# Spreading the inverse denominators over their heads with split fp32r products instead of fp32 products

## The chip, the cores and the metric

The kernel runs on all 8 cores of one Trainium2 chip. Each core takes 2 of the 16 batches, with its own copy of the weights; the cores do not talk to each other. The metric is the device time of the slowest core, in microseconds (us). A product on TensorE (PE) appears in the profile as a weight load (PEld, LDWEIGHTS) and a MATMUL; VectorE is DVE, ScalarE is ACT, GpSimd is POOL, SyncE is SP.

## The reference

For x of shape 16 x 1024 x 256 in float32 it computes

```
n = layernorm(x)
q, k, v = n @ Wq.T, n @ Wk.T, n @ Wv.T      (16 heads of 16)
q, k = elu(q) + 1, elu(k) + 1
num = q . cumsum(k v^T)     over the positions, causal
den = max(q . cumsum(k), 1e-6)               one number per position and head
x = x + layernorm((num / den) @ Wo.T)
x = x + layernorm(ffn(layernorm(x)))         ffn: 256 -> 1024 -> 256, ternary weights, gelu, layernorm
```

The change concerns the division by den: den has one value for a token and a head, num has 16 values for a token and a head, so the inverse of den has to be spread over the 16 rows of its head.

## The kernel before

Tiles are 128 tokens, 16 tiles on a core (T = 0 to 15), in 4 blocks of 512 tokens (g = 0 to 3); r is the tile's place in its block. Each engine has its own instruction list, written out by hand tile by tile (`one_batch` under each engine), and engines are tied together by semaphores alone; what follows a waiting instruction on the same engine waits too.

The denominators of a whole block are made at once, at the end of the block before (for block 0, inside tile 0). PE sums q times the running sum of k into the heads (`denominators`, L1107). DVE takes the result out of PSUM with a floor (`den_floor`, L736) and inverts it (`den_invert`, L741) into `den_inv`, 128 x 128: a partition holds one head of one tile, a column one token. In tile 0 these two stand in DVE's list at L960, ahead of the centring of w_oT, the normalising of block 1 and the output product's operand. In tiles 3, 7 and 11 they stand at L1008, near the end of the tile, ahead of the moments of the next tile and of `write_x1` (L923).

Each tile then spreads its part over the rows of the heads (`spread_den`, L1095): two products on PE, one for each half of the 256 channels, with the 64 x 128 selection matrix `head_rows` (zeros and ones, written once at L664) as the weights and 64 rows of `den_inv` as 128 moving columns. Both are float32, and an fp32 product is two LDWEIGHTS and MATMUL pairs in the trace. The result goes to the second half of PSUM bank g1; ACT copies it to `den_rows` (L569, by the helper at L399), and DVE multiplies the numerators by it to form `oT` (L976), which PE multiplies with w_oT (L1405).

In PE's list a tile goes so: scores (L1262), the hidden layer of tile T - 2 (L1182), the transposes of x1 (L1190), `spread_den` (L1103), one projection of the next block (L1071, L1081 or L1091), the numerators (L1276, L1286), keys times values (L1301), the transposes of u (L1211), the output product (L1405), and the rest of the next block's projections. In tile 0 `spread_den` stands behind the keys times values. The output projection of the hidden layer (L1222) uses fp32r operands split into a high and a low part, as do L1071, L1081 and L1182; their products have 256 or 512 moving columns. `total_abs` (L1124) is an fp32 product with 128 x 128 weights and one moving column, made twice in the start. `keep_clock` (L1131) issues bf16 products whose results nobody reads.

Of the kernel before, what the change touches and what calls it, by code (L numbers as in the profile page):

```python
# [9 lines left out]
F32R = mybir.dt.float32r  # L10
ALU = mybir.AluOpType
# [3 lines left out]
P = 128  # L15
# [5 lines left out]
def reached(engine, semaphore, count):  # L21

    if isinstance(count, int) and count <= 0:
        return
    engine.wait_ge(semaphore, count)


def sandwich_block(nc, x, w_kqv_t, w_o_t, w_fc_t, w_proj_t, ln_w, ln_b_cols, out):
# [5 lines left out]
    BATCHES, LEN, D = x.shape  # L34
# [3 lines left out]
    KH = D // P  # L38
# [16 lines left out]
    with ExitStack() as ctx:  # L55
        def sb(name, shape, dt=F32):
            return ctx.enter_context(nc.sbuf_tensor(name, shape, dt))

        def sem(name):
            return ctx.enter_context(nc.semaphore(name))  # L60
# [6 lines left out]
        bank_g1 = ps[:, 7, :]  # L67
# [40 lines left out]
        qk_sum = sb("qk_sum", [P, KH, BLK])  # L108
        den = sb("den", [P, P])
        den_inv = sb("den_inv", [P, P])  # L110
        head_rows = sb("head_rows", [P, 2, KH, P])
        head_cols = sb("head_cols", [P, 2, 2 * HD])
        den_rows = sb("den_rows", [P, KH, P])
        v_pad = sb("v_pad", [P, BPB, TB, H, 2 * HD])
# [65 lines left out]
        k_ready, q_ready = sem("k_ready"), sem("q_ready")  # L180
        q_par_ready, q_par_rest, k_sum_ready, qk_sum_ready = sem("q_par_ready"), sem("q_par_rest"), sem("k_sum_ready"), sem("qk_sum_ready")
        head_rows_ready = sem("head_rows_ready")
        den_done, den_read, den_inv_ready, den_spread = sem("den_done"), sem("den_read"), sem("den_inv_ready"), sem("den_spread")
        den_rows_ready = sem("den_rows_ready")
        v_done, v_ready, k_tok_done, k_tok_ready = sem("v_done"), sem("v_ready"), sem("k_tok_done"), sem("k_tok_ready")
        scores_done, num_done, oT_ready = sem("scores_done"), sem("num_done"), sem("oT_ready")
# [208 lines left out]
        def _(act):  # L395
# [159 lines left out]
            def one_batch(batch, first, last):  # L555
                for t, T in slots(batch):
                    g, _, r = block_tile(T)
                    front, early = has_front(t, last), first and t < TB
                    blk, b = g + 1, (g + 1) % BPB
# [90 lines left out]
        def _(dve):  # L650
            ve_ = nc.vector
# [6 lines left out]
            for s in range(2):  # L658
                op = ve_.tensor_copy(causal_sub[s * SUB:(s + 1) * SUB], causal[s * SUB:(s + 1) * SUB, s * SUB:(s + 1) * SUB])
# [9 lines left out]
            for i in range(2):  # L669
                op = ve_.tensor_copy(head_cols[:, i, i * HD:(i + 1) * HD], headblock[:, 0:P:HH])  # L670
# [67 lines left out]
            def den_invert(blk):  # L738

                reached(dve, den_read, blk + 1)  # L740
                ve_.reciprocal(den_inv[:], den[:]).then_inc(den_inv_ready, 1)  # L741

            def split_xnT(h, bank, blk):

                reached(dve, xnT_hi_ready, blk * KH + (h + 1))
                ve_.tensor_tensor(xnT_lo[:, h], bank, xnT_hi[:, h], ALU.subtract).then_inc(xnT_lo_ready, 1)
# [157 lines left out]
            for e in range(2):  # L904
                op = ve_.tensor_scalar(q_par[:, 0, :, :, e], qT[:, 0, 0].rearrange("p (r s t) -> p r s t", r=TB, s=2),
                                       parity[:, e:e + 1], None, ALU.mult)
# [21 lines left out]
            def one_batch(batch, first, last):  # L928
                for t, T in slots(batch):
# [29 lines left out]
                    if first and t == 0:  # L959
                        den_floor(bank_g0, 0)  # L960
                        den_invert(0)
                        dve.wait_ge(w_o_mean_ready, 1)
                        for a in range(KH):
                            op = ve_.tensor_scalar(w_oT[:, a], w_oT[:, a], w_o_mean[:, a:a + 1], None, ALU.add)
                        op.then_inc(w_o_ready, 1)
                        for pair in range(2):
                            first_normalised(1, pair)
                        ahead_moments(0)
# [38 lines left out]
                    if front and r == 3:  # L1007
                        den_floor(bank_s[1], nblk)  # L1008
                        den_invert(nblk)
# [40 lines left out]
        def _(pe):  # L1050
            te = nc.tensor
# [43 lines left out]
            def spread_den(r, g):  # L1095


                if r == 0 and g == 0:
                    pe.wait_ge(head_rows_ready, 2)
                reached(pe, den_inv_ready, g + 1)  # L1100
                rows = slice(r // 2 * SUB, (r // 2 + 1) * SUB)
                for a in range(KH):
                    op = te.matmul(bank_g1[:, D + a * P:D + (a + 1) * P], head_rows[rows, r % 2, a],  # L1103
                                   den_inv[rows], start=True, stop=True, skip_group_check=True)
                op.then_inc(den_spread, 1)

            def denominators(bank, blk):  # L1107
# [30 lines left out]
            for r in range(TB):  # L1138
                reached(pe, xn_ready, r + 1)
                for h, bank in enumerate((bank_g0, bank_s[3])):  # L1140
                    op = te.transpose(bank[:, r * P:(r + 1) * P], xn[:, 0, r, h * P:(h + 1) * P], ident[:])
# [164 lines left out]
            def one_batch(batch, first, last):  # L1306
                for t, T in slots(batch):
# [31 lines left out]
                    if T:  # L1339
                        spread_den(r, g)  # L1340
# [52 lines left out]
                    if T == 0:  # L1393
                        spread_den(r, g)
# [70 lines left out]
def build(shapes):  # L1465

    nc = bass.Bass("TRN2", target_bir_lowering=False)
    args = [nc.dram_tensor(name, shape, F32, kind="ExternalInput").ap() for name, shape in shapes]
    out = nc.dram_tensor("out", shapes[0][1], F32, kind="ExternalOutput").ap()
    sandwich_block(nc, *args, out)  # L1470
    return nc
# [22 lines left out]
```

## Time and profile before

| what | value |
|---|---|
| median of 3 runs | 250.34 us (250.06 to 250.39) |
| profiled execution, its own time | 250.12 us |
| its span on the slowest core (core 3) | 248.3 us |
| spans of the 8 cores | 246.0 to 248.3 us |
| PE busy | 217.2 us, 87% of the span |
| DVE busy | 188.0 us, 76% |
| ACT busy | 139.3 us, 56% |
| POOL busy | 115.2 us, 46% |
| mean granted TensorE clock, core 3 | 0.945 of full speed |

The time of a run holds some 1.8 us around the span of the slowest core. Busy shares are means over stages with different limits: in the first quarter DVE's list is long and PE has gaps, later PE is nearly always busy. The chain of waits, followed back from the last instruction, says what set the end in each stage.

### The profile page before, as it was taken

How to read it: one execution, taken by the hardware profiler on the slowest of the kernel's cores; microseconds unless marked ns; L12 is line 12 of the kernel's file. 1: busy time of each engine (PE TensorE's matmuls, PEld its weight loads, DVE VectorE, ACT ScalarE, POOL GpSimd, SP SyncE). 2: the span in 40 equal slices, each digit the busy share in tenths (PEclk: the TensorE clock that was granted, in tenths of full speed). 3: DMA queues.
4: the chain of work that ended last, by engine and by line, in shares of the span. 5: the costliest groups of instructions: out<-in, count | busy, mean ns of one | idle time of the engine just before them, and what ended most of it. 6: DMA issues, size and time to landing. Idle time of an engine off the chain costs nothing.

```text
span 248.3 us, 9618 instructions; the slowest of 8 cores (246.0 to 248.3 us)
## 1 busy us (share of the span) xinstructions
PE 217.2 (87%) x3543; PEld 173.4 (70%) x3543; DVE 188.0 (76%) x426; ACT 139.3 (56%) x285; POOL 115.2 (46%) x211
## 2 busy tenths in 40 slices
PE   7599949589996899999968999999969999999870
PEld 2278536456975778798847788897857887887760
DVE  5769679682799786778988766567997787887774
ACT  2257582077654675759536484779446635536560
POOL 4220243192095454528392335354572553855343
PEclk9979997799999999999985999999976999999997
DMA  5996000000000000000000000000000000000001
GB/s 125 296 294 219 3 1 4 3 1 0 5 0 3 23 6 3 21 5 22 7 21 3 24 4 21 4 3 24 3 24 4 26 6 20 24 4 23 21 22 44
DMA packets 7197, 8.48 MB, mean 34 GB/s; under 512 B 624, under 2 KB 6768, under 8 KB 7152
## 3 DMA queue, kind: packets, MB, share of 16 engines
q1 hardware_dynamic: 6864, 7.61, 10.2%
q8 instruction: 29, 0.48, 0.8%
q10 hardware_dynamic: 288, 0.26, 0.3%
q14 instruction: 16, 0.13, 0.2%
HBM read 5.77 MB, written 2.10 MB: 32 GB/s over the span
## 4 chain that ended last, share of the span: by engine, by line
PE 48%; DVE 20%; issue 13%; ACT 10%; DVEq 4%; POOL 3%; ACTq 1%; POOLq 0%
PE ps L1071 8%; PE ps L1182 7%; PE ps L1211 6%; PE ps L1222 5%; PE ps L1405 5%; PE ps L1286 3%; PE ps L1081 3%; DVEq L681 3%; PE ps L1262 3%; PE ps L1103 2%; DVE qk_sum L731 2%; PE ps L1276 2%; ACT q_par L444 2%; DVE uT L837 2%; DVE ln_stats L680 2%
## 5 line engine op out<-in xcount | busy, mean ns | idle before, releaser
L314 POOL TENSOR_TENSOR ln_ve<-ln_mv,eps_col 128x1 f32<-128x1 f32 x40 | 12.9, 322 | 84.8 <-DVE ln_mv L683 84.8
L1222 PE MATMUL ps<-w_projT,uT 128*128 128x256 f32 x240 | 32.1, 283 | 0.6 <-ACT uT L399 0.6
L1222 PEld LDWEIGHTS ps<-w_projT,uT 128*128 128x128 f32 x240 | 29.4, 188 | 2.4 <-issue 2.2
L478 ACT ACTIVATE hid_u<-ps,x_rstd 128x512 f32<-128x512 f32 x30 | 20.6, 687 | 15.5 <-PE ps L1182 15.5
L356 POOL TENSOR_TENSOR probs<-raw,causal_sub 128x512 f32<-128x512 f32 x16 | 20.9, 1308 | 16.2 <-ACT raw L399 16.2
L837 DVE TENSOR_TENSOR uT<-ps,uT 128x512 fp32r<-128x512 f32 x30 | 19.7, 687 | 8.3 <-ACT uT L399 8.1
L503 ACT ACTIVATE hid_sq<-hid_u,hid_neg_mean 128x1024 f32<-128x1024 f32 x15 | 17.3, 1154 | 11.2 <-DVE hid_neg_mean L822 11.2
L1211 PE MATMUL ps<-ident,hid_u 128*128 128x128 f32 x120 | 19.1, 299 | 4.1 <-DVE hid_u L830 3.4
L830 DVE SCALAR_TENSOR_TENSOR hid_u<-hid_u,hid_neg_mean,ln_w_rows 128x512 f32<-128x512 f32 x30 | 21.3, 748 | 1.6
L1405 PE MATMUL ps<-w_oT,oT 128*128 128x256 f32 x64 | 18.7, 419 | 4.1 <-DVE oT L976 3.9
L399 ACT ACTIVATE uT<-ps 128x512 fp32r<-128x512 f32 x30 | 17.1, 596 | 8.2 <-PE ps L1211 7.9
L1182 PE MATMUL ps<-w_fcT,x1T_hi 128*128 128x512 f32 x64 | 21.4, 416 | 0.0
L317 POOL TENSOR_TENSOR ln_rstd<-ln_ve,minus_half 128x1 f32<-128x1 f32 x24 | 19.2, 800 | 3.5 <-POOL ln_ve L314 0.2
L399 ACT ACTIVATE raw<-ps 128x512 f32<-128x512 f32 x16 | 9.5, 595 | 19.7 <-PE ps L1262 19.7
L1182 PE MATMUL ps<-w_fcT,x1T_lo 128*128 128x512 f32 x64 | 19.9, 393 | 0.0
L1211 PEld LDWEIGHTS ps<-ident,hid_u 128*128 128x128 f32 x120 | 14.2, 152 | 6.4 <-issue 5.7
L1405 PEld LDWEIGHTS ps<-w_oT,oT 128*128 128x128 f32 x64 | 11.9, 207 | 7.0 <-issue 5.9
L1286 PE MATMUL ps<-probs,v_pad 64*32 64x64 f32 x1024 | 14.6, 240 | 1.6 <-POOL probs L356 1.3
L1071 PE MATMUL ps<-xnT_hi,w_kqv_hi 128*128 128x512 f32 x32 | 12.5, 473 | 2.2 <-ACT xnT_hi L399 1.2
L1286 PEld LDWEIGHTS ps<-probs,v_pad 64*32 64x32 f32 x1024 | 12.0, 113 | 3.4 <-issue 2.6
L1182 PEld LDWEIGHTS ps<-w_fcT,x1T_lo 128*128 128x128 f32 x64 | 12.0, 188 | 2.8
L802 DVE TENSOR_TENSOR probs<-ps,causal_sub 128x512 f32<-128x512 f32 x16 | 11.0, 690 | 3.8 <-PE ps L1262 3.8
(166 smaller groups left out, 527.1 us busy)
## 6 DMA issues: line engine op xcount, KB each, us to landing
out<-out_sb SPq DMA_DIRECT2D x16, 128.0 KB, 1.7
x_all<-x SPq DMA_DIRECT2D x3, 512.0 KB, 10.6
hid_u<-w_fc_t SPq DMA_DIRECT2D x1, 1024.0 KB, 10.4
v_pad<-w_proj_t SPq DMA_DIRECT2D x1, 1024.0 KB, 14.0
k_tok<-w_kqv_t SPq DMA_DIRECT2D x3, 256.0 KB, 6.3
ln_w_rows<-ln_w SPq DMA_DIRECT2D x1, 512.0 KB, 9.6
x_all<-x ACTq DMA_DIRECT2D x2, 128.0 KB, 3.6
x_all<-x SPq DMA_DIRECT2D x2, 128.0 KB, 2.6
```

The source lines that it names most:

```text
L317: pl.tensor_tensor(col, ve[n][:], minus_half[:, 0:1], ALU.pow).then_inc(ln_rstd[n], 1)
L356: pl.tensor_tensor(probs[:, 0:2].rearrange("p j h e t -> p (j h e) t"), raw[:].rearrange("p j g t -> p (j g) t"), causal_sub[:].unsqueeze( ...
L399: return sc.activation(dst, src, ACT.Copy)
L478: sc.activation(hid_of(n)[:, half * HALF_F:(half + 1) * HALF_F], ffn_bank(n)[half], ACT.Gelu, scale=x1_rstd[:, n % 4:n % 4 + 1], accum_out ...
L830: ve_.scalar_tensor_tensor(u_of(n)[:, cols], hid_of(n)[:, cols], hid_neg_mean[:, n % 2:n % 2 + 1], ln_w_rows[:, cols], ALU.add, ALU.mult). ...
L837: ve_.tensor_tensor(uT_of(n, 1)[:, cols], ffn_bank(n)[half], uT_of(n, 0)[:, cols], ALU.subtract).then_inc(uT_lo_ready, 1)
L1071: op = te.matmul(bank, w[:, a, cols], xT[:, a], start=i == 0, stop=i == len(parts) - 1)
L1182: op = te.matmul(ffn_bank(n)[half], part[:, a], w_fcT[:, a, half * HALF_F:(half + 1) * HALF_F], start=i == 0, stop=i == 3)
L1211: op = te.transpose(ffn_bank(n)[half][:, c * P:(c + 1) * P], u_of(n)[:, f * P:(f + 1) * P], ident[:])
L1222: op = te.matmul(y_out(n), uT_of(n, i)[:, c * P:(c + 1) * P], w_projT[:, c], start=i == 0 and c == 0, stop=i == 1 and c == FC - 1)
L1286: op = te.matmul(num_out[j * 2 * HD:(j + 1) * 2 * HD, s, h * SUB:(h + 1) * SUB], v_pad[toks, b, r, h * HH + 2 * j + e], probs[toks, j, h, ...
L1405: op = te.matmul(bank_g1[:, 0:D], oT[:, a], w_oT[:, a], start=a == 0, stop=a == KH - 1)
```

## The change

DVE follows the inversion with a copy of `den_inv` to fp32r (`den_inv_hi`) and a subtraction that leaves the rest in fp32r (`den_inv_lo`), each behind a wait on the step before. `head_rows` becomes fp32r. PE waits for the low part where it waited for the inverse, and makes four fp32r products a tile, a high and a low part into the same PSUM columns for each half of the channels, where it made two fp32 products.

```diff
-        head_rows = sb("head_rows", [P, 2, KH, P])
+        den_inv_hi = sb("den_inv_hi", [P, P], F32R)
+        den_inv_lo = sb("den_inv_lo", [P, P], F32R)
+        head_rows = sb("head_rows", [P, 2, KH, P], F32R)
...
                 reached(dve, den_read, blk + 1)
                 ve_.reciprocal(den_inv[:], den[:]).then_inc(den_inv_ready, 1)
+                reached(dve, den_inv_ready, blk + 1)
+                ve_.tensor_copy(den_inv_hi[:], den_inv[:]).then_inc(den_hi_ready, 1)
+                reached(dve, den_hi_ready, blk + 1)
+                ve_.tensor_tensor(den_inv_lo[:], den_inv[:], den_inv_hi[:], ALU.subtract).then_inc(den_lo_ready, 1)
...
-                reached(pe, den_inv_ready, g + 1)
+                reached(pe, den_lo_ready, g + 1)
                 rows = slice(r // 2 * SUB, (r // 2 + 1) * SUB)
                 for a in range(KH):
-                    op = te.matmul(bank_g1[:, D + a * P:D + (a + 1) * P], head_rows[rows, r % 2, a],
-                                   den_inv[rows], start=True, stop=True, skip_group_check=True)
+                    for part in (den_inv_hi, den_inv_lo):
+                        op = te.matmul(bank_g1[:, D + a * P:D + (a + 1) * P], head_rows[rows, r % 2, a], part[rows],
+                                       start=part is den_inv_hi, stop=part is den_inv_lo, skip_group_check=True)
                 op.then_inc(den_spread, 1)
```

## Rows read from the trace of the kernel before

**Rows 1.** The page's first line; the chain's share of the span by line.
```profile
span 248.3 us, 9618 instructions; the slowest of 8 cores (246.0 to 248.3 us)
...
by line: issue 13.2%; PE ps L1071 8.4%; PE ps L1182 7.2%; PE ps L1211 5.7%; PE ps L1222 4.8%; PE ps L1405 4.7%; PE ps L1286 3.1%; PE ps L1081 2.9%; DVEq L681 2.9%; PE ps L1262 2.9%; PE ps L1103 2.3%; DVE qk_sum L731 2.1%; PE ps L1276 2.0%; 
```

**Rows 2.** The chain in tile 4: start us, us, what.
```profile
88.97 0.64 PE ps L1103 x4
89.61 1.60 PE ps L1071 x6
...
93.86 0.86 PE ps L1405 x4
```

**Rows 3.** DVE's timeline in tile 0: start us, us, engine, line, operation.
```profile
28.08 0.29 DVE L736 TENSOR_SCALAR den<-ps 128x128 f32<-128x128 f32 x1 [0.86 <-PE ps L1117]
28.47 0.95 DVE L741 RECIPROCAL den_inv<-den 128x128 f32<-128x128 f32 x1
29.34 0.52 DVE L964 TENSOR_SCALAR w_oT<-w_oT,w_o_mean 128x256 f32<-128x256 f32 x2
...
33.61 0.43 DVE L680 BATCH_NORM_STATS2 ln_stats<-ps 128x6 f32<-128x256 f32 x1 [1.26 <-PE ps L1405]
```

**Rows 4.** The chain where the start's DVE work ends.
```profile
51.45 1.30 DVE w_projT L789
...
52.99 1.07 PE ps L1162 x8
```

**Rows 5.** The instructions of L1103: duration ns min/median/max, first and last start.
```profile
L1103 PEld LDWEIGHTS ps<-den_inv,head_rows x64: 182/187/188, 29.5 to 223.5; 64*128 64x128 f32 x64
L1103 PE MATMUL ps<-den_inv,head_rows x64: 272/272/373, 29.6 to 223.6; 64*128 64x128 f32 x64
```

**Rows 6.** Weight loads of L1103 in tile 4, timeline in narrow windows.
```profile
89.01 0.41 PEld L1103 LDWEIGHTS ps<-den_inv,head_rows 64*128 64x128 f32 x3
...
89.23 0.19 PEld L1103 LDWEIGHTS ps<-den_inv,head_rows 64*128 64x128 f32 x1
```

**Rows 7.** Weight loads of L1124, the fp32 product with one moving column, timeline.
```profile
38.56 0.19 PEld L1124 LDWEIGHTS ps<-abs_sum,ones 128*128 128x128 f32 x1
...
38.56 0.30 PEld L1124 LDWEIGHTS ps<-abs_sum,ones 128*128 128x128 f32 x2
```

**Rows 8.** Loads by form (busy us, mean ns), and 16 fp32r products in the chain.
```profile
L1222 PEld LDWEIGHTS ps<-w_projT,uT 128*128 128x128 f32 x240 | 29.4, 188 | 2.4 <-issue 2.2
...
L1131 PEld LDWEIGHTS ps<-idle_rows 128*128 128x128 bf16 x33 | 3.5, 112 | 6.4 <-issue 4.5
...
97.52 1.89 PE ps L1222 x16
```

**Rows 9.** DVE operations that resemble those added.
```profile
6.20 0.22 DVE L675 TENSOR_SCALAR uT<-ident 128x128 fp32r<-128x128 f32 x1
...
L664 DVE COPY head_rows<-ident x4: 278/287/291, 4.7 to 5.4; 64x256 f32<-64x256 f32 x4
...
L815 DVE TENSOR_TENSOR state_add<-ps,pair_block 128x128 f32<-128x128 f32 x14 | 3.9, 281 | 0.0
```

**Rows 10.** DVE behind the inversions of blocks 1, 2 and 3, timeline; last, the chain.
```profile
92.76 0.42 DVE L976 TENSOR_TENSOR oT<-ps,den_rows 128x256 f32<-128x256 f32 x1
...
144.61 0.21 DVE L822 TENSOR_SCALAR hid_neg_mean<-hid_sum 128x1 f32<-128x1 f32 x1 [0.39 <-ACT hid_u L478]
...
147.16 0.42 DVE L976 TENSOR_TENSOR oT<-ps,den_rows 128x256 f32<-128x256 f32 x1 [0.48 <-PE ps L1286]
...
195.98 0.21 DVE L822 TENSOR_SCALAR hid_neg_mean<-hid_sum 128x1 f32<-128x1 f32 x1 [0.60 <-ACT hid_u L478]
...
197.96 0.41 DVE L976 TENSOR_TENSOR oT<-ps,den_rows 128x256 f32<-128x256 f32 x1
...
198.52 1.10 PE ps L1405 x4
```

**Rows 11.** One stretch of the start: us, busy us of each engine, granted clock.
```profile
46.00:50.00 4.00, 3.79 (x11) 3.10 (x12) 2.34 (x6) 0.00 (x0) 1.29 (x2) 0.62 0.00 0
```

More of the change, by code:

```diff
@@ L182, in sandwich_block @@
         head_rows_ready = sem("head_rows_ready")
-        den_done, den_read, den_inv_ready, den_spread = sem("den_done"), sem("den_read"), sem("den_inv_ready"), sem("den_spread")
+        den_done, den_read, den_spread = sem("den_done"), sem("den_read"), sem("den_spread")
+        den_inv_ready, den_hi_ready, den_lo_ready = sem("den_inv_ready"), sem("den_hi_ready"), sem("den_lo_ready")
         den_rows_ready = sem("den_rows_ready")
```

## The prediction

> **What bounds the kernel now.** I read the span and the chain of waits first, then the timeline of each stretch that the change touches. Over the whole span the chain gives `spread_den` 2.3% of 248.3 us, 5.7 us [rows 1]. In a tile where PE is the bound it is a piece of 0.64 us, right between the transposes of x1 and the next projection [rows 2]; 5.7 / 0.64 makes 9 such tiles of the 16 (2, 4, 5, 8, 9 and 12 to 15). There PE runs its list without a gap, so a nanosecond of PE is a nanosecond of the end. In the other seven the chain runs through DVE or ACT when `spread_den` comes, and its length costs nothing. The start is another stage: from the inversion of block 0 on, DVE works its list almost without a gap [rows 3] up to the last ternary weights, and PE waits for those [rows 4]. DVE's only pause shown there, 1.26 us, is for PE's output product, which itself waited for `oT` from DVE; it moves along and absorbs nothing. So the change touches two bounds: PE in nine tiles, DVE in the start.
>
> **PE, part by part.** Before: two fp32 products are four pairs of load and MATMUL, 64 in the run, each load 187 ns from issue to end and each MATMUL 272 ns [rows 5]. These are latencies; the cost is the distance of starts: loads two apart start at 89.01 and 89.23, so 0.11 us a pair (0.107 taken) [rows 6]. The first MATMUL is 373 instead of 272 ns, as its load hides behind nothing [rows 5]. A tile thus costs 0.107 for the first load and 4 x 0.107, in all 0.535 us, and about 0.1 of turnaround that stays.
>
> After: four fp32r products are again four pairs, each with a 128-column load. What one MATMUL streams gets shorter: 16 fp32r products of 256 columns take 1.89 us, 0.118 each [rows 8], so 128 columns need at most 0.059. But the load does not: L1124 streams a single column, and its two loads still start 0.30 - 0.19 = 0.11 us apart [rows 7]. A load of 128 four-byte columns occupies 0.107 us whatever streams. The fp32r load of L1222 lasts 188 ns, as the fp32 load of L1103 does (187), while a bf16 load lasts 112 [rows 5, 8]; so I take fp32r loads at the fp32 price. The pitch stays 0.107, and only the last product, with no load behind it, gets shorter: 0.107 + 3 x 0.107 + 0.107 + 0.059 becomes 4 x 0.107 + 0.059 = 0.487 us, **0.048 us less a tile**.
>
> The price of an fp32r product on 128 columns stands in no row, so both ends: at best it is bound by columns alone, 0.059; at worst it is no cheaper than the fp32 product of the same width, two passes of 0.107 = 0.214. I take 0.107, because L1124 is the nearest row for the load and the load binds; the ends are rivals below.
>
> Against this stands the Trainium skill, "TensorE: Matmul & The Clock Gate", section "Back-to-back issue gap": a stream of load and matmul pairs at 128 columns sustains about 81 ns a matmul. By it a pair here would take 0.081, and the saving in a tile would be about 0.15 us instead of 0.05. The two-load row says 0.11 for four-byte weights [rows 7], so the sum goes by the row.
>
> **DVE, part by part.** Today the inversion starts at 28.47 and the next instruction at 29.34: 0.87 us [rows 3]. Afterwards: 0.95 for the reciprocal, 0.10 for a dependent step (den ends at 28.37, the reciprocal starts at 28.47 [rows 3]), 0.22 for the copy (a one-source 128 x 128 operation that writes fp32r took 0.22 [rows 9]), 0.10, 0.28 for the subtraction (two sources, 128 x 128: 281 ns [rows 9]), less the 0.08 by which the next one starts early (29.42 against 29.34 [rows 3]): 1.57 us, **0.70 more per block**. If the copy takes as long as the two-source one it is 0.76.
>
> - Block 0 (tile 0): queued behind the two new waits are the centring of w_oT, the normalising of block 1 and `oT`; ACT's `den_rows` and the sums of absolute weights wait for PE's spread, which moves by the same 0.70. Everything on the way to rows 4 comes later alike: **+0.70**, nothing hides it.
> - Block 1 (tile 4): `oT` ends at 93.18, PE's output product starts at 93.86 [rows 10, 2]. With 0.15 from DVE's end to PE's start (198.37 to 198.52 [rows 10]) the slack is 0.53, so **+0.17**.
> - Block 2 (tile 8): DVE waits 0.39 for ACT and 0.48 for PE before `oT` [rows 10]; together over 0.70: **0**. If that cover were gone, 0.70.
> - Block 3 (tile 12): DVE waits 0.60 for ACT [rows 10]; `oT` stands flush with PE, so **+0.10** is left.
> - PE's own wait for the low part in these three tiles is hidden: `spread_den` comes behind the scores and the hidden layer, well after the part is ready.
> - `head_rows` as fp32r: four copies of 287 ns [rows 9] in the start. L675 wrote fp32r at 0.22 for 128 columns, about the copies' pace, so 0; if fp32r halved their pace, about 4 x 0.13 = 0.5 more.
>
> **The sum.** PE's saving counts in seven of the nine tiles, as in tiles 4 and 12 `oT` ends last: -7 x 0.048 = -0.34. With +0.70 + 0.17 + 0.10 it is **+0.63 us**. The profiled execution took 250.12 us, 0.22 under the median of 250.34; against it that makes 250.75, against the median 250.97: **251.0 us**. A measurement of this kernel can tell about 0.2%, 0.5 us, from no change, so +0.63 lies just beyond it. Its own range: a pitch of 0.118, as at 256 columns, leaves -0.14 (+0.83), the slower copy adds 0.06 three times, the `head_rows` copies up to 0.5; half the start's shift absorbed takes 0.35 off: 250.5 to 251.8.
>
> **The rivals.**
> - **A, faster: fp32r loads are cheap.** Place: the pitch p in `spread_den`. If the load hides and the columns bind, p = 0.059 and a tile costs 5 x 0.059, about 0.29 instead of 0.535: 7 x 0.24 = -1.68, with +0.97 from DVE -0.71: 249.6 us. It decides for faster below p = 0.085, and beyond what can be told below about 0.07. For it: the bf16 load is short [rows 8]. Against it: the fp32r load lasts as long as the fp32 one, and L1124. With the skill's 81 ns it would be a tie, not a gain.
> - **B, much slower: an fp32r product this narrow costs what an fp32 one does**, by its rate or because it is carried out as two passes (so the change would not do what it says). Then p = 0.214, +0.43 a tile, 9 x 0.43 = 3.85. PE's lateness covers DVE's in tiles 4 and 12, so with the start's 0.70: +4.55, 254.9 us; a little more if the other tiles lose their slack. For it: every fp32r product now has 256 or 512 columns, so no row excludes it. Against it: 128 columns would then take longer than 256 do.
> - **C, the start is hit harder: the clock.** The added 0.70 falls where PE has nothing to do and the clock is unsteady: 0.62 between 46 and 50 us, a mixture of 2.4 and 1.2 GHz [rows 11]. One more such stretch: 4.0 us at 0.62 hold 2.5 us of work at full clock, so +1.5 on top: 252.5 us. For it: PE idles longer before `spread_den` in tile 0. Against it: a shift can just as well move idle time out of a bad stretch.
>
> **The numbers.** My forecast 0.52, A 0.13, B 0.21, C 0.11, others 0.03. Within the forecast, slower by over 0.2% holds a little over half (+0.63 against 0.5), same most of the rest. A gives 0.09 faster and 0.04 same; B and C are all slower. Together: faster 0.12, same 0.26, slower 0.62. The range from 249.9 to 255.4 takes in the forecast, C and most of B, with a part of A.
>
> **What would show it.** Right: 64 instructions at L1103 as before, starts 0.107 us apart, a piece of about 0.59 instead of 0.64 in the chain; DVE's operation behind the inversion in tile 0 0.70 later, and the first product at L1162 late by as much; tile 4's L1405 some 0.2 late. Starts 0.06 apart mean A; 0.21 apart, or 128 instructions, mean B; a granted clock lower over 20 to 60 us means C. The prediction is wrong if the start's delay does not reach L1162, or if the pitch moves from 0.107 at all.

## The result, and the profile after

**Slower, by a little.** The ratio of the changed kernel to the one before on the same chip is 1.0067, with an interval of 1.0043 to 1.0091: +1.7 us, between +1.1 and +2.3. Runs in which one die had a lower granted clock are left out, here and below; the two that remain of the changed kernel took 251.95 and 251.96 us, against 250.06 to 250.39 before. The forecast was 251.0 us, its range 249.9 to 255.4, its sum +0.63: the direction was right, the size somewhat over a third of what came, and the terms below the sum are further off than the sum.

The profiled execution took 251.95 us. From its page, the first line, the busy times and the chain's shares by line:

```profile
span 250.4 us, 9634 instructions; the slowest of 8 cores (247.3 to 250.4 us)
PE 217.5 (87%) x3543; PEld 173.4 (69%) x3543; DVE 188.8 (75%) x434; ACT 139.6 (56%) x285; POOL 115.6 (46%) x211
PE ps L1078 8%; PE ps L1190 5%; PE ps L1413 5%; PE ps L1219 5%; PE ps L1230 5%; DVEq L684 3%; PE ps L1294 3%; PE ps L1088 3%; PE ps L1270 2%; DVE uT L844 2%; DVE ln_stats L683 2%; PE ps L1284 2%; PE ps L1111 2%; DVE qk_sum L734 2%; DVE y L865 1%
```

The span is 2.1 us longer [rows 1]. PE has as many products as before; DVE has eight operations more, two in each of the four blocks. `spread_den` is now L1111; on the chain it has 2% still.

**The products.** The instructions of L1111 on the slowest core (duration in ns min/median/max, first and last start), and its weight loads in tile 4 as a timeline (start us, us):

```profile
L1111 PEld LDWEIGHTS ps<-den_inv_hi,head_rows x32: 182/186/188, 30.3 to 225.4; 64*128 64x128 f32 x32
L1111 PE MATMUL ps<-den_inv_hi,head_rows x32: 270/286/325, 30.3 to 225.4; 64*128 64x128 f32 x32
L1111 PEld LDWEIGHTS ps<-den_inv_lo,head_rows x32: 186/187/188, 30.4 to 225.5; 64*128 64x128 f32 x32
L1111 PE MATMUL ps<-den_inv_lo,head_rows x32: 268/271/273, 30.4 to 225.5; 64*128 64x128 f32 x32
```

```profile
91.22 0.18 PEld L1111 LDWEIGHTS ps<-den_inv_hi,head_rows 64*128 64x128 f32 x1 [0.17 <-issue]
91.33 0.19 PEld L1111 LDWEIGHTS ps<-den_inv_lo,head_rows 64*128 64x128 f32 x1
91.44 0.19 PEld L1111 LDWEIGHTS ps<-den_inv_hi,head_rows 64*128 64x128 f32 x1
91.55 0.19 PEld L1111 LDWEIGHTS ps<-den_inv_lo,head_rows 64*128 64x128 f32 x1
```

There are 32 + 32 pairs, as many as the two fp32 products gave [rows 5]; the loads last 187 ns, as those did, and start 0.11 us apart, as those did [rows 6]: 0.109 in the median of all eight cores, in both kernels. In the chain of tile 15 the four pairs are a piece of 0.59 us, where it was 0.64 before. By the pitch alone rivals A (0.06) and B (0.21, or twice the instructions) are out.

By the rule of the Trainium skill ("TensorE: Matmul & The Clock Gate", section "Back-to-back issue gap") a stream of pairs at 128 columns would have had a distance of about 81 ns. These rows differ, with 0.11 us for weights of four bytes, and the measurement decides.

**The split.** DVE's timeline in tile 0, beside [rows 3]:

```profile
28.08 0.29 DVE L739 TENSOR_SCALAR den<-ps 128x128 f32<-128x128 f32 x1 [0.88 <-PE ps L1125]
28.47 0.95 DVE L744 RECIPROCAL den_inv<-den 128x128 f32<-128x128 f32 x1
29.52 0.23 DVE L746 CAST den_inv_hi<-den_inv 128x128 fp32r<-128x128 f32 x1
29.86 0.29 DVE L748 TENSOR_TENSOR den_inv_lo<-den_inv,den_inv_hi 128x128 fp32r<-128x128 f32 x1
30.07 0.61 DVE L971 TENSOR_SCALAR w_oT<-w_oT,w_o_mean 128x256 f32<-128x256 f32 x2
```

The copy takes 0.23, the subtraction 0.29; each starts about 0.10 after what it depends on has ended. The centring of w_oT starts 30.07 - 28.47 = 1.60 after the start of the inversion instead of 0.87: +0.73, where the prediction had +0.70. Its two operations together then take 0.61 instead of 0.52 [rows 3], which makes +0.82 from there on.

**Where the time went.** One span against one span doesn't show it, since the clock differs between the cores in the start. So here is the distance in us between the starts of one instruction in consecutive tiles, as the median over the cores whose granted clock was full throughout the step (columns with a star: over all eight; of shift16, in which cores 4 and 5 had a mean clock near 0.86, over the other six). First by `oT`, DVE's operand of the output product; the first column is from `den` to `oT` in tile 0:

```
kernel          0     3->4   4->5   6->7*  7->8*  8->9   10->11 11->12 12->13 13->14 14->15
before         3.65  13.04  13.32  14.69  13.47  13.32  13.06   9.95   9.18   9.86   9.18
after          4.47  13.94  12.97  14.20  13.42  13.28  13.07  10.60   9.17  10.27   9.18
split_only     4.47  13.94  13.01  14.21  13.18  13.46  13.07  10.58   9.17  10.39   9.17
products_only  3.65  13.01  13.27  14.69  13.42  13.28  13.07   9.96   9.18   9.72   9.17
one_part       3.65  13.00  12.83  14.69  13.20  13.77  13.07   9.96   9.52   9.18   9.17
pool_split2    3.90  13.00  13.27  14.69  13.41  13.30  13.07  10.05   9.18  10.25   9.17
shift16        3.65  13.16  13.20  15.04  13.49  13.32  13.06   9.96   9.18  10.20   9.18
after_shift33  4.47  13.77  12.97  14.69  13.44  13.28  13.42  10.30   9.18   9.79   9.18
mask_first     4.47  13.94  12.97  14.20  13.44  13.28  13.07  10.54   9.19   9.93   9.17
```

Then by PE's output product itself (L1405 before, L1413 after), which is what the end depends on:

```
kernel          0     3->4   4->5   8->9   11->12 12->13 13->14 14->15
before         4.33  13.42  13.32  13.32   9.96   9.93   9.06   9.18
after          5.15  13.94  13.35  13.28  10.59   9.98   9.45   9.18
split_only     5.15  13.94  13.39  13.32  10.58  10.14   9.45   9.17
products_only  4.33  13.38  13.27  13.28   9.96   9.79   9.10   9.17
one_part       4.33  13.16  13.06  13.77  11.00   9.14   9.18   9.17
pool_split2    4.58  13.38  13.27  13.27  10.14  10.28   9.10   9.17
shift16        4.33  13.42  13.32  13.32   9.96   9.97   9.45   9.18
after_shift33  5.15  13.84  13.29  13.28  10.30   9.87   9.10   9.18
mask_first     5.15  13.94  13.35  13.28  10.54   9.66   9.45   9.17
```

The changed kernel against the one before: +0.82 in tile 0, +0.52 in tile 4, +0.03 in tile 5, -0.49 in tile 7, -0.05 and -0.04 in tiles 8 and 9, +0.64 in tile 12, +0.05 in tile 13, +0.39 in tile 14; steps not listed are equal within 0.04. Tiles 7 and 8 are taken from the first table, the others from the second. That sums to +1.87. What lies between tiles 0 and 3 depends on the clock: there the mean over eight cores is 48.43 us before and 48.65 after, +0.22. Together +2.1, against 2.1 between the two slowest cores and 2.0 between the means of eight, and within the interval of the runs. The sum mixes two instructions and medians of different cores, so its hundredths are not to be leaned on.

### The profile page after: what moved, and what is told of

The parts are those of the page before. It is cut to its first block, busy times and chain, and to the rows that moved or that the text cites. A ratio compares the mean times of both kernels' runs of the same rounds, so it can differ in the third digit from the quotient of the medians.

```text
span 250.4 us, 9634 instructions; the slowest of 8 cores (247.3 to 250.4 us)
## 1 busy us (share of the span) xinstructions
PE 217.5 (87%) x3543; PEld 173.4 (69%) x3543; DVE 188.8 (75%) x434; ACT 139.6 (56%) x285; POOL 115.6 (46%) x211
## 4 chain that ended last, share of the span: by engine, by line
PE 46%; DVE 21%; issue 15%; ACT 9%; DVEq 4%; POOL 4%; ACTq 1%; POOLq 0%
PE ps L1078 8%; PE ps L1190 5%; PE ps L1413 5%; PE ps L1219 5%; PE ps L1230 5%; DVEq L684 3%; PE ps L1294 3%; PE ps L1088 3%; PE ps L1270 2%; DVE uT L844 2%; DVE ln_stats L683 2%; PE ps L1284 2%; PE ps L1111 2%; DVE qk_sum L734 2%; DVE y L865 1%
## 5 line engine op out<-in xcount | busy, mean ns | idle before, releaser
L317 POOL TENSOR_TENSOR ln_ve<-ln_mv,eps_col 128x1 f32<-128x1 f32 x40 | 10.8, 271 | 86.5 <-DVE ln_mv L686 86.4
L506 ACT ACTIVATE hid_sq<-hid_u,hid_neg_mean 128x1024 f32<-128x1024 f32 x15 | 17.3, 1153 | 11.5 <-DVE hid_neg_mean L829 11.5
L1413 PE MATMUL ps<-w_oT,oT 128*128 128x256 f32 x64 | 19.3, 429 | 4.0 <-DVE oT L983 3.8
L1219 PEld LDWEIGHTS ps<-ident,hid_u 128*128 128x128 f32 x120 | 13.5, 146 | 7.4 <-issue 6.8
L1413 PEld LDWEIGHTS ps<-w_oT,oT 128*128 128x128 f32 x64 | 11.9, 207 | 7.2 <-issue 6.0
```

The costliest lines, as they stand in the source:

```text
L1219: op = te.transpose(ffn_bank(n)[half][:, c * P:(c + 1) * P], u_of(n)[:, f * P:(f + 1) * P], ident[:])
L1413: op = te.matmul(bank_g1[:, 0:D], oT[:, a], w_oT[:, a], start=a == 0, stop=a == KH - 1)
```

## The experiments

**One part of the change each.** Theory: the split on DVE makes the loss, in the start and in tiles 4 and 12, and the products alone are hardly a change. Rivals: the products lose something (they go with fp32r `head_rows`), or the split and the products only lose together.

split_only is the kernel before with the split, whose two results nobody reads:

```
                 ve_.reciprocal(den_inv[:], den[:]).then_inc(den_inv_ready, 1)
+                reached(dve, den_inv_ready, blk + 1)
+                ve_.tensor_copy(den_inv_hi[:], den_inv[:]).then_inc(den_hi_ready, 1)
+                reached(dve, den_hi_ready, blk + 1)
+                ve_.tensor_tensor(den_inv_lo[:], den_inv[:], den_inv_hi[:], ALU.subtract).then_inc(den_lo_ready, 1)
```

> The kernel before, with the two split operations added on DVE behind the inversion; PE still waits for the inverse and makes its two fp32 products, and nobody reads the split. Theory (the change's loss is DVE's lateness; the products give a little back): slower than the kernel before by 1.6 to 2.4 us, at least as much as the change itself (+1.6), with steps in the start (about +0.8 at the first oT), at tile 4 (taken back by tile 7), at tile 12 (+0.6) and tile 14 (+0.4). Rival 1 (the fp32r products on 128 columns are what costs): within 0.3 us of the kernel before. Rival 2 (my forecast's sum, +0.97 from DVE): +1.0 us.

Measured: 252.56 and 253.40 us, the kernel before on the same chip 250.44 to 251.76 (median 250.8); too few runs for an interval. In the tables it has the changed kernel's steps: 5.15, 13.94, 10.58, 9.45. So the split alone brings the losses of the change. What the products give back is the difference of these two kernels: 0.04 in tile 5 and 0.04 in tile 9, nothing in tiles 4, 12, 14 and 15 (tile 13 is spoken of below).

products_only makes the new products without the split: the inversion writes fp32r itself, and the same value is multiplied twice.

```
-        den_inv = sb("den_inv", [P, P])
-        head_rows = sb("head_rows", [P, 2, KH, P])
+        den_inv = sb("den_inv", [P, P], F32R)
+        head_rows = sb("head_rows", [P, 2, KH, P], F32R)
...
+                    for i in range(2):
+                        op = te.matmul(bank_g1[:, D + a * P:D + (a + 1) * P], head_rows[rows, r % 2, a],
+                                       den_inv[rows], start=i == 0, stop=i == 1, skip_group_check=True)
```

> The four fp32r products alone: DVE writes the inverse straight in fp32r, no split, and both products of a pair use it, so the low part is left out and the spread is doubled (the layernorm behind the output product takes a common factor out). DVE issues as many instructions as before. Theory: starts of products stay 0.107 us apart, a tile costs about 0.05 us less where PE is the bound, so 0.2 to 0.5 us faster than the kernel before. Rival 1 (products are what costs): +1 us or more. Rival A of the prediction (loads hide): -1.5 us or more, starts 0.06 apart.

Measured: 0.997 [0.9943, 0.9997]. The start is as before (4.33), and tiles 4, 5, 8 and 9 are 0.04 to 0.05 shorter: the predicted 0.048 a tile, in the tiles in which PE really binds. In tiles 14 and 15 nothing is saved.

one_part leaves the low part out altogether: one fp32r product for each half, the rest as in products_only. It measures what a pair costs on the path.

> As products_only, but with one fp32r product for each half of the channels, two a tile: the low part is left out. If a weight load of 128 columns costs 0.107 us whatever follows it, a tile costs 2 x 0.107 + 0.06 = 0.27 us instead of 0.535: -0.26 us in each of the nine tiles where the chain runs through the spread, so about 2.0 us faster than the kernel before (-1.4 to -2.4). If the pair costs less than the load (rival A), the gain over products_only is under 1 us. If waits on DVE take the place (as in tiles 4 and 12), about -1.0.

Its weight loads:

```profile
L1104 PEld LDWEIGHTS ps<-den_inv,head_rows x32: 182/184/186, 29.3 to 225.0; 64*128 64x128 f32 x32
```

Measured: 0.9986 [0.9947, 1.0025]; the expected gain did not come. The tables tell why. In tiles 4, 5 and 8 the step is 0.26, 0.26 and 0.27 shorter: 0.05 as in products_only and 0.22 for two pairs, so 0.11 us for a pair on the path too, the pitch of the loads. In tiles 14 and 15 two pairs less are worth nothing: 9.18 and 9.17, against 9.06 and 9.18 before (tile 15 is the clean case, as tile 14's step begins behind a stall of PE in the kernel before). And tile 9 lost 0.46 and tile 12 1.04; tile 13 is 0.79 shorter, as the stall that the kernel before has there is gone. In the chain of waits of this kernel's slowest core the loss of tile 9 stands as a stall of PE, without a wait:

```profile
149.97 1.05 issue
```

**Why tiles 14 and 15 don't shrink.** Theory after these runs: in the last tiles PE waits for DVE once a tile, and `spread_den` lies in time that this wait fills up. Tile 15 of the changed kernel, DVE's timeline and then PE's:

```profile
225.97 0.21 DVE L829 TENSOR_SCALAR hid_neg_mean<-hid_sum 128x1 f32<-128x1 f32 x1 [0.66 <-ACT hid_u L481]
226.29 1.41 DVE L837 SCALAR_TENSOR_TENSOR hid_u<-hid_u,hid_neg_mean,ln_w_rows 128x512 f32<-128x512 f32 x2
227.62 0.41 DVE L856 TENSOR_TENSOR x1T_lo<-ps,x1T_hi 128x256 fp32r<-128x256 f32 x1
227.96 0.41 DVE L983 TENSOR_TENSOR oT<-ps,den_rows 128x256 f32<-128x256 f32 x1
```

```profile
225.14 0.32 PE L1111 MATMUL ps<-den_inv_hi,head_rows 64*128 64x128 f32 x1
...
227.19 1.29 PE L1219 MATMUL ps<-ident,hid_u 128*128 128x128 f32 x8
228.51 1.10 PE L1413 MATMUL ps<-w_oT,oT 128*128 128x256 f32 x4
```

DVE waits 0.66 for ACT's gelu, then works without a pause to the end of `oT` at 228.37; the output product starts 0.14 later. The transposes of u take 1.29 instead of the 1.09 that they take in tile 4, where `hid_u` is ready earlier: PE is being held. ACT's gelu depends on the hidden layer, which stands ahead of `spread_den` in PE's list. So the loop is hidden layer, gelu, mean and centring, `oT`, output product, and L1111 lies beside it; that one_part's two pairs less left tile 15 at 9.17 bears it out. The chain shows PE nearly without a gap there, because the holds are small gaps (two of 0.04 in tile 14) and stretched instructions.

**The same split on another engine.** Theory: with the split on POOL, and taken out of DVE's list, that list is not longer, so the steps into tiles 4 and 12 go; the start keeps less than 0.82. Rival: POOL is late itself, and its mask makes up a new wait.

```
+            def den_split(blk):
+                reached(pool, den_inv_ready, blk + 1)
+                pl.tensor_copy(den_inv_hi[:], den_inv[:]).then_inc(den_hi_ready, 1)
+                reached(pool, den_hi_ready, blk + 1)
+                pl.tensor_tensor(den_inv_lo[:], den_inv[:], den_inv_hi[:], ALU.subtract).then_inc(den_lo_ready, 1)
...
+                        den_split(0)
...
+                    if has_front(t, last) and t % TB == TB - 1:
+                        den_split(T // TB + 1)
```

> The change with the two split operations on POOL instead of DVE, in POOL's idle time (tile 0 behind its mask, else at the end of the block's last tile). Theory (DVE's lateness is the whole loss): the loss goes, and what is left is the products' saving: -0.5 to +0.2 us against the kernel before, so 1.4 us or more faster than the change. Rival 1 (products): as slow as the change, +1.6. Rival 3 (PE's wait for the low part in tile 0 is on the path): +0.5 or more, with the first oT late.

By what is left out above, none of the runs of its first set remains (258.5 to 264.6 us); the same kernel again:

> The kernel of pool_split once more, as its first runs were disturbed throughout. By the steps between tiles on undisturbed cores in its first trace (start +0.3 for the later spread in tile 0, no step at tiles 4 and 12, about +0.3 at tile 14 from PE's own pause), theory: between -0.3 and +0.8 us against the kernel before, at least 0.8 us faster than the change. Rival (the products cost): +1.6.

POOL's timeline in tile 0 (of core 5, its slowest):

```profile
30.58 0.44 POOL L340 CAST den_inv_hi<-den_inv 128x128 fp32r<-128x128 f32 x1 [1.26 <-DVE den_inv L754]
31.17 0.45 POOL L342 TENSOR_TENSOR den_inv_lo<-den_inv,den_inv_hi 128x128 fp32r<-128x128 f32 x1
```

Measured: 1.0075 [1.004, 1.011]; the expectation was missed, while its steps held. Tile 0 loses 0.25 instead of 0.82, tile 4 nothing, tile 12 0.18. But tiles 0 to 3 took 49.31 us in the mean of its cores, 0.9 more than before, and tile 13 0.35 more. The second is PE's stall (below). The first is more than its time at the lower clock explains (10.3 us between tiles 0 and 3, where mask_first had 10.2 and took 48.53); its cause stays open, and with it whether this change of engine gains anything as a whole.

**Tile 12: POOL's mask, or DVE's list?** There PE's numerators wait for POOL's mask, which waits for an inverse deviation of late moments. mask_first puts the mask ahead of that deviation in tile 12 of the changed kernel:

```
-                    if after_front:
+                    if after_front and T != 12:
...
-                    if T and not after_front:
+                    if T and not after_front or T == 12:
```

> The changed kernel, with POOL's mask in tile 12 ahead of the inverse deviation of x1 (L317, L320) instead of behind it, so that POOL's mask no longer waits for DVE's moments. Theory (the +0.65 from tile 11 to tile 12 is DVE's lateness handed on through POOL: moments of x1, inverse deviation, mask, numerators): the step falls from 10.60 to 10.2 to 10.4, where DVE's own mask, 0.8 us late, ends last; -0.2 to -0.4 us in all. Rival (the output product's operand is late, as my forecast had it, or PE's list is longer): the step stays at 10.60.

Measured: 1.0059 [1.0038, 1.008], and the step into tile 12 is 10.54 against 10.60: 0.06 less, not the expected part of 0.65. The theory that POOL passes the delay on falls. What it is stands in DVE's timeline of tile 12, first of the changed kernel, then of the kernel before on a core at full clock (core 5):

```profile
192.76 0.95 DVE L744 RECIPROCAL den_inv<-den 128x128 f32<-128x128 f32 x1
...
196.94 0.69 DVE L809 TENSOR_TENSOR probs<-ps,causal_sub 128x512 f32<-128x512 f32 x1
197.55 0.20 DVE L829 TENSOR_SCALAR hid_neg_mean<-hid_sum 128x1 f32<-128x1 f32 x1
...
199.57 0.41 DVE L983 TENSOR_TENSOR oT<-ps,den_rows 128x256 f32<-128x256 f32 x1
```

```profile
191.17 0.95 DVE L741 RECIPROCAL den_inv<-den 128x128 f32<-128x128 f32 x1
...
194.52 0.69 DVE L802 TENSOR_TENSOR probs<-ps,causal_sub 128x512 f32<-128x512 f32 x1
195.31 0.21 DVE L822 TENSOR_SCALAR hid_neg_mean<-hid_sum 128x1 f32<-128x1 f32 x1
...
197.29 0.41 DVE L976 TENSOR_TENSOR oT<-ps,den_rows 128x256 f32<-128x256 f32 x1
```

From the inversion to `oT` DVE has no wait in either; the one gap before, ahead of `hid_neg_mean`, is 195.31 - 195.21 = 0.10. The distance grows from 6.12 to 6.81. The 0.60 of ACT's lateness in [rows 10] was on the slowest core, and its windows say why (us, busy us and count of PE, PEld, DVE, ACT, POOL, then the granted clock; core 3 first, core 5 below it):

```profile
183.00:190.00 7.00, 6.32 (x156) 5.08 (x148) 5.76 (x12) 4.63 (x8) 2.12 (x3) 0.53 0.01 4
183.00:190.00 7.00, 5.69 (x164) 4.29 (x165) 6.57 (x15) 4.28 (x8) 3.03 (x4) 1.00 0.02 4
```

Core 3 ran PE at nearly half speed there, so PE's hidden layer, and ACT after it, came late; on the other seven cores that wait is 0.10 or less. And it is that small because a pause of DVE without a wait stands in this step ahead of the inversion, 0.37 us ahead of `y_n` in the kernel before and 0.41 ahead of `uT` in the changed one (such pauses are the next subject). In shift16, which moves the pause elsewhere, the cores at full clock wait 0.42 to 0.45 there, and the step is 9.96 all the same. after_shift33, whose pause falls into the step to tile 11, loses 0.36 in that step and 0.34 in the one to tile 12. So the +0.64 is the split together with the pause; with the pause elsewhere the split's part in tile 12 is some 0.3 (0.73 less 0.44, and the 0.34).

**Tile 14, where nothing was changed.** In the trace, DVE has pauses of 0.18 to 0.45 us without a wait, and but for one at the very start of its list they all stand at records 128 apart (59, 187, 315 and so on, semaphore records counted). A kernel shows one at three to six of these records, the same ones on all eight cores; at the others none is to be seen. The change adds four records a block, so a pause falls on another instruction. Theory: tile 14's +0.39 is such a pause that came onto the path. Rival: the split's delay in some way. shift16 is the kernel before with 16 records more, and no split: waits that are already met, at two places where DVE is idle.

```
+            for _ in range(8):
+                dve.wait_ge(idle_ready, 1)
```

> The kernel before, with 16 waits more on DVE, all on a semaphore that has long been reached, in two idle places of DVE's list in the start (8 behind the first memset, 8 ahead of the mask of tile 0). Nothing else changes; by block 3 DVE's list is as many records longer as in the change. Theory (DVE pauses about 0.4 us at every 128th record of its list, whatever stands there, and the change's 4 records a block move these pauses onto other instructions): the step from oT of tile 13 to that of tile 14 grows from 9.86 by 0.3 to 0.45 us, as in the change (10.27), with the pause ahead of the mean of the hidden layer; other pauses move too, so the step from tile 6 to 7 falls by up to 0.5 if that one leaves its place. In all -0.3 to +0.5. Rival (the change's +0.40 there comes from the split or the products): this step stays at 9.86.

after_shift33 is the changed kernel with 33 of them, 11 at each of three places.

> The changed kernel with 33 such waits in idle places of DVE's list in the start (11 behind the first memset, 11 ahead of the mask of tile 0, 11 ahead of the floor of block 0), so that the pauses fall 33 records earlier in the program, two of them right ahead of places where DVE waits anyway. Theory: the step from tile 13 to 14 falls back from 10.27 to 9.8 to 9.9, the step from tile 3 to 4 (13.94 in the change, 13.04 before) falls by 0.2 to 0.3, as the pause ahead of the mask leaves; the rest of tile 4's step, DVE's lateness, stays. Against the changed kernel 0.3 to 0.8 us less, so +0.8 to +1.4 against the kernel before. Rival (no pauses by count): as the changed kernel, +1.6.

DVE's timeline in tile 14, changed kernel, kernel before (core 5) and shift16 (core 0):

```profile
216.03 0.18 DVE L686 BATCH_NORM_AGGREGATE fin_mv<-fin_stats 128x2 f32<-128x6 f32 x1
216.79 0.21 DVE L829 TENSOR_SCALAR hid_neg_mean<-hid_sum 128x1 f32<-128x1 f32 x1 [0.58 <-ACT hid_u L481]
```

```profile
214.23 0.18 DVE L683 BATCH_NORM_AGGREGATE fin_mv<-fin_stats 128x2 f32<-128x6 f32 x1
214.63 0.21 DVE L822 TENSOR_SCALAR hid_neg_mean<-hid_sum 128x1 f32<-128x1 f32 x1 [0.22 <-ACT hid_u L478]
```

```profile
213.85 0.18 DVE L685 BATCH_NORM_AGGREGATE fin_mv<-fin_stats 128x2 f32<-128x6 f32 x1
214.60 0.21 DVE L824 TENSOR_SCALAR hid_neg_mean<-hid_sum 128x1 f32<-128x1 f32 x1 [0.57 <-ACT hid_u L478]
```

Measured: shift16 1.001 [0.9986, 1.0034], and 9.45 in tile 14, just the changed kernel's number, with every other step in the second table as before (tile 13 within 0.04). after_shift33 1.0085 [1.0053, 1.0118]: 9.10 in tile 14, so the loss is gone there; but tile 11 has 0.36 more and the end after the last `oT` 0.34 more (22.64 to the end of the span instead of 22.29). So in tile 14 the instruction on which the pause falls decides, and the split's delay does not.

**Tile 7, which became shorter.** Here a pause alone costs: shift16, whose pause falls on `uT`, has 15.04 instead of 14.69, where its expectation had a gain. The changed kernel has a pause of 0.37 in tile 7 as well, and still gains 0.49. DVE's and POOL's timelines there, on core 5, kernel before and then changed kernel:

```profile
130.28 2.08 DVE L731 TENSOR_TENSOR qk_sum<-qT,k_sum 128x1024 f32<-128x1024 f32 x1
...
130.02 1.26 POOL L356 TENSOR_TENSOR probs<-raw,causal_sub 128x512 f32<-128x512 f32 x1
```

```profile
132.47 1.25 DVE L734 TENSOR_TENSOR qk_sum<-qT,k_sum 128x1024 f32<-128x1024 f32 x1
...
131.36 1.28 POOL L359 TENSOR_TENSOR probs<-raw,causal_sub 128x512 f32<-128x512 f32 x1
```

DVE's `qk_sum` takes 2.08 us where POOL's mask runs beside it for 1.00 us, and 1.25 where it does so for 0.17. In the traces of all kernels its length follows that overlap: in this block 1.23 to 1.25 us with 0.15 to 0.17 of it, 1.75 with 0.67 (two cores of pool_split2, which have 14.42 in tile 7), 2.07 to 2.09 with 1.00. So -0.49 is -0.84 from the overlap and +0.35 from the pause. All kernels with DVE's list as the change has it show both (split_only and mask_first too); in after_shift33, without the pause in tile 7, `qk_sum` is back at 2.08 and the step at 14.69. Why POOL's mask comes half a microsecond earlier against `oT` in the changed kernel was not taken apart.

**PE's stall** in tile 13, in the chain of the changed kernel:

```profile
208.20 0.48 PE ps L1219 x3
208.68 0.59 issue
209.27 0.77 PE ps L1219 x5
```

It is at the same MATMUL, no. 3080 of PE's list, in every kernel with 3543 products, and not there in one_part, which has 3511 and has stalls elsewhere (the 1.05 above). Its size varies from core to core and from run to run (the gap between the starts is 0.67 to 1.76 us), which is why tile 13 reads between 9.66 and 10.28 in the second table; no step into tile 13 is put down to the change.

## Why the prediction came out so, step by step

- **PE's pitch: right.** 0.107 predicted, 0.11 read, and 0.22 for two pairs on the path in one_part. With that A and B fall. Two of the sums around it do not come out as written: the left side of the 0.487 has one 0.107 too many (0.594), and by the right side a pitch of 0.118 would leave 7 x 0.004 = 0.03 of PE's saving and not 0.14. The forecast of +0.63 rests on neither slip.
- **PE's saving, -0.34: the price was right, the count was not.** 0.04 to 0.05 a tile came, but in tiles 5, 8 and 9 alone, some -0.14; tile 2 is hidden by the clock. The step that failed: "There PE runs its list without a gap, so a nanosecond of PE is a nanosecond of the end." In tiles 14 and 15 the loop goes through ACT and DVE, as tile 15's rows show, and two pairs less change nothing; tile 13 can't be read for PE's stall.
- **The split, +0.70: +0.73 at the next operation, +0.82 at the first output product.** Right in its way; the other 0.09 lies between the two operations of w_oT's centring, and why was not taken apart. The later start does reach L1162: from `den` its first product starts 25.68 us later before, 26.74 after, in the mean of the cores. The clock scatters this as much (24.91 to 26.60 before), so look at the earliest cores: 24.61 among the 32 of the four kernels with the start as before, 25.42 among the 32 of the four with the split on DVE, +0.81. The fp32r `head_rows` cost nothing: its four copies take 278 to 292 ns, as before.
- **Tile 4, +0.17: +0.52.** The slack of 0.53 at `oT` was taken against a PE that stays where it is. Two things were missed, both in these timelines of the changed kernel, DVE's and then PE's:

```profile
91.45 0.48 DVE L865 SCALAR_TENSOR_TENSOR y<-ps,ffn_rstd,bias_rows 128x256 f32<-128x256 f32 x1
...
93.06 0.69 DVE L809 TENSOR_TENSOR probs<-ps,causal_sub 128x512 f32<-128x512 f32 x1 [0.27 <-issue]
...
95.96 0.42 DVE L983 TENSOR_TENSOR oT<-ps,den_rows 128x256 f32<-128x256 f32 x1
```

```profile
92.29 0.70 PE L1078 MATMUL ps<-xnT_hi,w_kqv_hi 128*128 128x512 f32 x2 [0.41 <-DVE y L865]
...
96.52 1.10 PE L1413 MATMUL ps<-w_oT,oT 128*128 128x256 f32 x4
```

  PE's projection waits until DVE has read the bank for y, which DVE does in the queue behind the split: PE idles 0.41, where before the projection followed the spread without a gap [rows 2]. And a pause of 0.27 ahead of DVE's mask brings `oT` to +0.90, so the output product, already 0.41 late, waits another 0.11 for it (`oT` ends at 96.38). 0.41 + 0.11 is the 0.52. The idling of PE stands on all eight cores; in after_shift33, without the pause ahead of the mask, the step is 13.84, 0.10 less.
- **Tile 8, 0: right.** The step is 13.42 against 13.47, which is PE's saving and nothing else.
- **Tile 12, +0.10: +0.64.** The cover of 0.60 came from a half-speed stretch of one core; the cores at full clock have 0.10 there, as a pause has used up the rest (0.44 in shift16), so nearly the whole split shows.
- **The start's clock, rival C: not settled.** Windows of core 5, before and after (columns as above):

```profile
40.00:46.00 6.00, 4.65 (x134) 3.43 (x134) 5.58 (x8) 1.36 (x3) 2.05 (x2) 0.74 0.02 4
46.00:52.00 6.00, 4.96 (x16) 4.05 (x17) 3.40 (x8) 0.96 (x2) 1.77 (x2) 0.72 0.00 0
```

```profile
40.00:46.00 6.00, 6.00 (x129) 4.67 (x129) 5.57 (x11) 1.74 (x4) 2.37 (x3) 0.51 0.02 4
46.00:52.00 6.00, 4.29 (x42) 3.41 (x27) 3.30 (x10) 0.00 (x0) 0.73 (x2) 0.50 0.01 3
```

  This core does run longer at 1.2 GHz. But cores of one execution differ as much, and so do kernels whose start is the same: between tiles 0 and 3 the mean time at that level is 9.0 us before, 11.5 after, 8.3 in products_only, 13.2 in one_part. The +0.22 to tile 3 is within that scatter; C's +1.5 did not come.
- **Not foreseen: the pauses.** +0.39 in tile 14, and in tile 7 -0.49, made of a pause and of a `qk_sum` that runs beside less of POOL's mask. Shown: the pauses move with the count of DVE's records, with no work changed. Not shown: what the engine does in them.

The measured 251.95 lies just above 251.8, the upper end that the prediction gave its likeliest case: the terms that it had mis-sized are more than the costs that it had bounded. DVE's terms came to 0.82 + 0.52 + 0.64 = 1.98 where the sum had 0.97. That the result is inside 249.9 to 255.4 is owed to the room left for B and C, and that the sum is not further off to luck: tile 14 and tile 7 nearly cancel.

## What to carry to other kernels

A slack read behind an inserted operation must be taken at the first thing that another engine waits for (here a bank to be read), not at the last; and on a core whose clock was full, since a wait on the slowest core may be made by its clock. Before a shorter operation is counted, look whether its engine is held once a loop by another: a chain of waits can show an engine without a gap where its instructions are merely stretched. And differences of 0.4 us in tiles that a change doesn't touch can come from the mere number of instructions: a kernel with as many idle ones added tells. So can an operation that gets longer or shorter by what runs beside it on another engine: compare its duration before and after.

## What the hardware showed that was not expected

- DVE pauses of 0.18 to 0.45 us without a wait, in all kernels and only at records 128 apart (but for the first few); 16 idle waits moved them, for +0.39 us in tile 14 and +0.35 in tile 7.
- DVE's `qk_sum` is as much longer as POOL's mask runs beside it: 1.24 us with 0.16 of overlap, 2.08 with 1.00.
- PE stalls at a fixed place in its list (MATMUL no. 3080 of 3543), with 0.67 to 1.76 us between the two starts; with 32 products less they are elsewhere, and cost about what the products had gained (0.46 and 1.04 - 0.79 + 0.12 against 0.26 + 0.26 + 0.27).
- fp32r products of 128 columns start 0.11 us apart, no closer than those of the fp32 kind, as their loads do.
- The split costs more time on POOL (0.44 and 0.45 us) than on DVE (0.23 and 0.29).
